# Attention kernel: index scores as three products of 64 rows on two halves of TensorE's array, with a new order of VectorE's work

## Chip, cores and metric

The kernel runs on one core of one Trainium2 chip. The metric is the device time of one execution of the whole program in microseconds (us); smaller is better. Engines: TensorE (PE, with its weight loads shown apart as PEld), VectorE (DVE), ScalarE (ACT), GpSimd (POOL) and SyncE (SP), which only issues DMAs here.

## What is computed

One macaron layer on x of 4 x 2048 x 256: half a feed-forward block, sparse attention, half a feed-forward block. The change touches the attention alone, whose reference is, cut to what matters:

```python
iq = (x @ w_iq.T + b_iq).reshape(B, S, 4, 64)
ik = x @ w_ik.T + b_ik
iw = x @ w_iw.T + b_iw
head_scores = jax.nn.relu(jnp.einsum('bqhd,bkd->bhqk', iq, ik))
index_scores = jnp.einsum('bhqk,bqh->bqk', head_scores, iw)
_, top_idx = jax.lax.top_k(index_scores, 64)
attn_bias = jnp.where(mask_of(top_idx), 0.0, -jnp.inf)
logits = jnp.einsum('bqd,bkd->bqk', Q, K) * scale + attn_bias
attn_out = jnp.einsum('bqk,bkd->bqd', softmax(logits), V)
```

Each query keeps the 64 keys with the best index scores, and the softmax runs over those.

## The kernel before

The program has three phases: the first feed-forward block with all projections, the attention, and the second feed-forward block. Operands of matrix products are held as a high part and a low part of type fp32r, whose sum is the fp32 value, so that one fp32 product becomes three products of parts (high x high, low x high, high x low; the helper `three`, L1529 to L1533).

The attention (`attention_phase`, L1315) works on 64 tiles of 128 queries, 16 for each of 4 batches, against the batch's 2048 keys. For a tile the steps are, with the names that the rows below use:

- Index scores: 8 units, numbered 0 to 7, one for each head and each half of the keys (1024 keys, two PSUM banks of 512). `score_unit` (L1535) puts a unit into one of the two buffers of `zp`; unit n waits until ScalarE has read unit n-2.
- ScalarE takes the relu of each unit (`relus`, L1660) and weights two heads (L1667). GpSimd adds the heads up in `u` (L1766 to L1777), VectorE adds the last head and gets `sc` (L1809).
- Selection on VectorE: 64 MAX8 over groups of 32 keys into `cand` (L1817), then 8 rounds of MAX8 and MATCH_REPLACE8 on the candidates (`round_best` L1836, `round_taken` L1841).
- Check of the selection: ScalarE marks the keys left out (`left`, L1686) and the tops (L1692), a small product on TensorE counts them (`pt<-ones,cnt`, L1592), ScalarE turns the count into `redo` (L1697), and VectorE reads `redo` before it masks.
- Logits: four banks of 512 keys with 6 products each (`lp`, L1531 to L1533). VectorE masks each bank (`pr<-lp,left`, L1877) and takes the negated maximum (`nm`, L1883). ScalarE takes the exponentials of the whole tile at once (`pr<-pr,nm`, L1678).
- Values: for each of four quarters, four transposes (`pt<-ident,pr`, L1558), the high part by ScalarE (`pTh`, L1674), the low part by VectorE (`pTl`, L1801), and 12 products (`op`, L1531 to L1533).

The order on each engine is written out by hand in the functions `tile` of TensorE (L1595), ScalarE (L1699) and VectorE (L1913); there is no scheduler, each engine works its list in order and waits on semaphores. Three tiles are in work at once: while VectorE selects for tile i, TensorE computes units of tile i+1, logits and check of tile i-1 and values of tile i-2. With the units as numbers, L0 to L3 for the banks of logits, T0 to T3 and V0 to V3 for the quarters of transposes and values, TensorE's round of one tile is:

0 1, L0, T0, L1, 2, T1, 3, V0, T2, 4, V1, T3, 5 6, V2, check, V3, 7, L2, L3, and again 0 1.

A unit before the change: the index keys lie in `ik` with the high part in rows 0 to 63 and the low part in rows 64 to 127, and the queries' high (and low) part is stored twice, in both halves of the rows. So one product over 128 rows gives high x (high + low) and a second one low x (high + low): four products of parts, in two instructions for each bank.

```python
for k in range(2):
    keys = slice(half * HALF + k * KN, half * HALF + (k + 1) * KN)
    for part in range(2):
        ins = pe.matmul(zp[:, n % 2, k * KN:(k + 1) * KN], iq[parity][:, part, head, :], ik[:, keys],
                        start=(part == 0), stop=(part == 1))
```

Of the kernel before, what the change touches and what calls it, by code (L numbers as in the profile page):

```python
# [14 lines left out]
P = 128  # L15
# [39 lines left out]
def sb(ctx, nc, name, shape, dt=FP32):  # L55
    return ctx.enter_context(nc.sbuf_tensor(name, shape, dt))
# [10 lines left out]
def f32(ap):  # L67

    return ap.bitcast(FP32)


def macaron_kernel(nc, d):


    d.kT = nc.dram_tensor("kT_scratch", [2, DC, P, ROWS], FP32).ap()
    d.qT = nc.dram_tensor("qT_scratch", [NT, P, 2, DC, P], FP32).ap()
    d.v = nc.dram_tensor("v_scratch", [2, P, NT, D], FP32).ap()
    d.ik = nc.dram_tensor("ik_scratch", [2, ID, ROWS], FP32).ap()
    d.iq = nc.dram_tensor("iq_scratch", [NT, 2, ID, IH, P], FP32).ap()
    d.iw = nc.dram_tensor("iw_scratch", [P, NT, IH], FP32).ap()  # L80
    d.x1 = nc.dram_tensor("x1_scratch", [ROWS, D], FP32).ap()
    d.x2 = nc.dram_tensor("x2_scratch", [ROWS, D], FP32).ap()

    with ExitStack() as outer:

        w = Tensors()
        w.w1h = sb(outer, nc, "w1h", [P, DC, F], FP32R)
        w.w1l = sb(outer, nc, "w1l", [P, DC, F], FP32R)
        w.w2h = sb(outer, nc, "w2h", [P, FC, D], FP32R)
        w.w2l = sb(outer, nc, "w2l", [P, FC, D], FP32R)  # L90
        w.wrh = sb(outer, nc, "wrh", [P, DC, E], FP32R)
        w.wrl = sb(outer, nc, "wrl", [P, DC, E], FP32R)
        w.b1c = sb(outer, nc, "b1c", [P, FC])
        w.b2b = sb(outer, nc, "b2b", [P, D])
        w.ident = sb(outer, nc, "ident", [P, P])
        w.mhalf = sb(outer, nc, "mhalf", [P, RT])
        w.epsilon = sb(outer, nc, "epsilon", [P, RT])
        w.ik = sb(outer, nc, "ik", [P, SEQ], FP32R)
        w.iq = sb(outer, nc, "iq", [P, 2, IH, P], FP32R)
        w.iw = sb(outer, nc, "iw", [P, 2, IH])  # L100
        w.ik_loaded = [sem(outer, nc, f"att_ik{half}_loaded") for half in range(2)]
        w.iq_loaded = [sem(outer, nc, f"att_iq{parity}_loaded") for parity in range(2)]
        w.iw_loaded = [sem(outer, nc, f"att_iw{parity}_loaded") for parity in range(2)]
        with ExitStack() as proj:
            w.wqkh = sb(proj, nc, "wqkh", [P, DC, 2 * D], FP32R)
            w.wqkl = sb(proj, nc, "wqkl", [P, DC, 2 * D], FP32R)
            w.wiqh = sb(proj, nc, "wiqh", [P, DC, D], FP32R)
            w.wiql = sb(proj, nc, "wiql", [P, DC, D], FP32R)
            w.wikh = sb(proj, nc, "wikh", [P, DC, ID], FP32R)
            w.wikl = sb(proj, nc, "wikl", [P, DC, ID], FP32R)  # L110
            w.wvwh = sb(proj, nc, "wvwh", [P, DC, D + IH], FP32R)
            w.wvwl = sb(proj, nc, "wvwl", [P, DC, D + IH], FP32R)
            w.bqkc = sb(proj, nc, "bqkc", [P, 2 * DC])
            w.biqc = sb(proj, nc, "biqc", [P, DC])
            w.bikc = sb(proj, nc, "bikc", [ID, 1])
            w.bvw = sb(proj, nc, "bvw", [P, D + IH])
            ffn_project_phase(nc, d, w)
        attention_phase(nc, d, w)
        ffn_phase(nc, d, w, "c", d.x2, d.out)


def ffn_project_phase(nc, d, w):
# [6 lines left out]
    with ExitStack() as ctx:  # L129
# [165 lines left out]
        def _(sp):  # L295
# [69 lines left out]
            def load_first_index():  # L365

                for half in range(2):
                    for part in range(2):
                        sp.dma_start(f32(w.ik[part * ID:(part + 1) * ID, half * HALF:(half + 1) * HALF]),
                                     d.ik[part, :, half * HALF:(half + 1) * HALF]).then_inc(w.ik_loaded[half], 16)  # L370
                    if half == 0:
                        for a in range(2):
                            sp.dma_start(f32(w.iq[a * ID:(a + 1) * ID, :, :, :]),
                                         d.iq[0:1, :, :, :, :].rearrange("t part d h q -> (t d) part h q")
                                         ).then_inc(w.iq_loaded[0], 16)
                for tile in range(2):
                    sp.dma_start(w.iw[:, tile, :], d.iw[:, tile:tile + 1, :].rearrange("p t h -> p (t h)")
                                 ).then_inc(w.iw_loaded[tile], 16)
# [936 lines left out]
def attention_phase(nc, d, w):  # L1315
# [13 lines left out]
    with ExitStack() as ctx:  # L1329
# [80 lines left out]
        def _(sp):  # L1410
# [4 lines left out]
                return not isinstance(g, int) or g > 0  # L1415

            def load_ik(b, half):
                row = at(b * SEQ + half * HALF)
                if positive(b):
                    sp.wait_ge(z_done, at(b * TB * NU - NU + (half + 1) * (NU // 2)))  # L1420
                for part in range(2):
                    sp.dma_start(f32(ik[part * ID:(part + 1) * ID, half * HALF:(half + 1) * HALF]),
                                 d.ik[part, :, bass.ds(row, HALF)]).then_inc(ik_loaded[half], 16)

            def load_k(b, quarters):
                for n in quarters:
# [100 lines left out]
        def _(pe):  # L1527
# [7 lines left out]
            def score_unit(i, n, parity):  # L1535

                head, half = UNITS[n]
                if n == 0:
                    pe.wait_ge(iq_loaded[parity], (i // 2 + 1) * 32)
                if n % (NU // 2) == 0:  # L1540
                    pe.wait_ge(ik_loaded[half], (i // TB + 1) * 32)
                if not isinstance(i, int) or i > 0 or n > 1:
                    pe.wait_ge(relu_set, i * NU + n - 1)
                for k in range(2):
                    keys = slice(half * HALF + k * KN, half * HALF + (k + 1) * KN)
                    for part in range(2):
                        ins = pe.matmul(zp[:, n % 2, k * KN:(k + 1) * KN], iq[parity][:, part, head, :], ik[:, keys],  # L1547
                                        start=(part == 0), stop=(part == 1))
                ins.then_inc(z_done, 1)

            def transposes(i, c):
# [42 lines left out]

            def tile(i, parity):  # L1595

                if live(i + 1):
                    score_unit(i + 1, 0, 1 - parity)
                    score_unit(i + 1, 1, 1 - parity)
# [26 lines left out]
                    check(i - 1)  # L1626
                if live(i - 2):
                    values(i - 2, 3)
                if live(i + 1):
                    score_unit(i + 1, 7, 1 - parity)  # L1630
                if live(i - 1):
                    logits(i - 1, 1 - parity, (2,))
                    logits(i - 1, 1 - parity, (3,))

            pe.wait_ge(const_set, 7)
            tile(-1, 1)
# [13 lines left out]
        def _(act):  # L1650
# [47 lines left out]

            def tile(i, parity):  # L1699
                if live(i - 2):  # L1700
                    exponentials(i - 2, parity)
                if live(i + 1):
                    relu(i + 1, 0)
# [16 lines left out]
                    high(i - 2, 3)  # L1720
                if live(i - 1):
                    compare_tops(i - 1)
                    left_out(i - 1, sc[:, 1 - parity, :])
                    check_result(i - 1)
                if live(i + 1):
                    relu(i + 1, 5)
                    weight(i + 1, 2, 1, 1 - parity)
                    relu(i + 1, 6)
                    weight(i + 1, 1, 1, 1 - parity)
                    relu(i + 1, 7)  # L1730

            act.wait_ge(const_set, 7)
            tile(-1, 1)
# [55 lines left out]
        def _(dve):  # L1789
# [123 lines left out]
            def tile(i, parity):  # L1913
# [12 lines left out]
                if live(i - 2):  # L1926
                    low(i - 2, 3)
                if live(i):
                    groups = group_best(mine, range(16, 52))
                if live(i - 1):  # L1930
                    checked(i - 1, sc[:, 1 - parity, :])
                    mask(i - 1, (0,))
                    mask(i - 1, (1,))
                if live(i):
                    groups = group_best(mine, range(52, 64))
                    n = round_best(0, groups)
                    n = round_taken(0, n)
                if live(i - 1):
                    mask(i - 1, (2,))
                    mask(i - 1, (3,))  # L1940
                    negative_maximum(i - 1)
                if live(i):
                    n = round_best(1, n)
                    n = round_taken(1, n)
                    n = round_best(2, n)
                    n = round_taken(2, n)
                    n = round_best(3, n)
                    later = best_of_later_ranks(groups)
                if live(i - 2):
                    inverse = inverse_sum(i - 2, parity)  # L1950
                if live(i):
                    n = round_taken(3, n)
                    n = round_best(4, n)
                    n = round_taken(4, n)
                    n = round_best(5, n)
                    n = round_taken(5, n)
                if live(i - 1):
                    low(i - 1, 0)
                if live(i - 2):
                    output(i - 2, inverse)  # L1960
                if live(i):
                    n = round_best(6, max(n, later))
                    n = round_taken(6, n)
                if live(i - 1):
                    low(i - 1, 1)
# [65 lines left out]
```

## Time and profile before

| | |
|---|---|
| median of 3 runs | 2521.64 us (2520.17 to 2522.27) |
| profiled execution, its own time | 2519.64 us |
| span of the profiled execution | 2517.8 us |
| TensorE busy in the span | 2410.5 us (96%) |
| VectorE busy | 2013.0 us (80%) |
| ScalarE busy | 1722.1 us (68%) |
| GpSimd busy | 1400.2 us (56%) |
| mean granted TensorE clock | 0.987 |

The profile is one execution. Its span runs from the first to the last instruction; the time of the execution also holds the 1.8 us around it. The span has three parts that the slices of the profile show: up to about 700 us the first block and the projections, from there to about 2080 us the attention, and then the second block. A busy TensorE in the profile is one whose records overlap without a gap; the distance from one start to the next tells what a product costs in a row.

### The profile page before, as it was taken

Reading aid. Unit: us, or ns where it says so; the run is one execution under the profiler, and the core shown is the slowest. Engines: PE = TensorE matmul, PEld = TensorE weight load, DVE = VectorE, ACT = ScalarE, POOL = GpSimd, SP = SyncE. Lnnn points to the kernel's source line nnn. Section 1 sums busy time; section 2 is a strip of 40 time slices with the busy share of each in tenths; the row PEclk is TensorE's granted clock in tenths of the full one; section 3 lists DMA queues with packets and bytes.
Section 4 is the critical chain, followed back from the end, with each engine's and each line's share of the span. In section 5 each row is a group of like instructions: output and inputs, shape, how many; then the busy total and the mean of one; then the engine's idle time right before and its main releaser. Section 6 shows DMA issues by size and latency. Waiting matters only on the chain. (4 is left out here: it accounts for less than half of the span.)

```text
span 2517.8 us, 51887 instructions
## 1 busy us (share of the span) xinstructions
PE 2410.5 (96%) x14316; PEld 2044.0 (81%) x14316; DVE 2013.0 (80%) x8829; ACT 1722.1 (68%) x2267; POOL 1400.2 (56%) x914
## 2 busy tenths in 40 slices
PE   7999999999859999999999999999999987999999
PEld 6888888787638888888888888888888866888888
DVE  6777777777648999999999999999999974666675
ACT  5454545454458899989999999999999953434342
POOL 3224242333468888888888888888888840000000
PEclk9999999999979999999999999999999998999999
DMA  4356574747771111341112511125211101121121
GB/s 127 82 161 166 146 183 130 193 125 199 188 222 50 51 50 50 100 150 50 50 50 67 183 50 50 50 58 162 80 50 50 50 21 57 59 67 58 59 65 42
DMA packets 222991, 239.52 MB, mean 95 GB/s; under 512 B 34784, under 2 KB 167904, under 8 KB 222944
## 3 DMA queue, kind: packets, MB, share of 16 engines
q1 hardware_dynamic: 222944, 238.96, 33.5%
q8 instruction: 21, 0.34, 0.1%
q14 instruction: 26, 0.21, 0.0%
HBM read 142.30 MB, written 96.60 MB: 95 GB/s over the span
## 5 line engine op out<-in xcount | busy, mean ns | idle before, releaser
L1660 ACT ACTIVATE relus<-zp 128x1024 f32<-128x1024 f32 x512 | 513.1, 1017 | 28.4 <-PE zp L1547 24.1
L1817 DVE MAX8 cand<-sc 128x8 f32<-128x32 f32 x4096 | 401.6, 184 | 0.1
L1777 POOL TENSOR_TENSOR u<-u,relus 128x1024 f32<-128x1024 f32 x127 | 306.0, 2409 | 18.2
L1772 POOL TENSOR_TENSOR u<-u,relus 128x1024 f32<-128x1024 f32 x127 | 305.5, 2405 | 18.2
L1769 POOL TENSOR_TENSOR u<-u,tie 128x1024 f32<-128x1024 f32 x127 | 306.0, 2409 | 10.6
L1547 PE MATMUL zp<-ik,iq 128*128 128x512 f32 x1024 | 280.5, 406 | 29.1 <-POOL tie L1753 21.8
L1667 ACT ACTIVATE relus<-relus,iw 128x1024 f32<-128x1024 f32 x256 | 295.3, 1154 | 12.2
L1531 PE MATMUL op<-v,pTh 128*128 128x256 f32 x1024 | 295.4, 288 | 0.1
L1533 PE MATMUL op<-v,pTh 128*128 128x256 f32 x1024 | 287.3, 281 | 0.0
L1532 PE MATMUL op<-v,pTl 128*128 128x256 f32 x1024 | 287.2, 280 | 0.0
L1547 PE MATMUL zp<-ik,iq_odd 128*128 128x512 f32 x1024 | 278.7, 404 | 3.2 <-ACT relus L1660 3.2
L1547 PEld LDWEIGHTS zp<-ik,iq 128*128 128x128 f32 x1024 | 185.7, 191 | 66.7 <-POOL tie L1753 22.0
L1801 DVE TENSOR_TENSOR pTl<-pt,pTh 128x512 fp32r<-128x512 f32 x256 | 176.4, 689 | 79.1 <-ACT pTh L1674 75.7
L1207 POOL TENSOR_TENSOR vec<-mvc,epsilon 128x4 f32<-128x4 f32 x16 | 4.5, 284 | 400.7 <-DVE mvc L1236 400.7
L1547 PEld LDWEIGHTS zp<-ik,iq_odd 128*128 128x128 f32 x1024 | 183.9, 189 | 39.7 <-ACT relus L1660 3.3
L1531 PE MATMUL lp<-kT,qT 128*128 128x512 f32 x512 | 209.3, 409 | 1.6 <-DVE mx L1877 1.5
L1533 PE MATMUL lp<-kT,qT 128*128 128x512 f32 x512 | 202.0, 395 | 0.0
L1532 PE MATMUL lp<-kT,qT 128*128 128x512 f32 x512 | 201.9, 394 | 0.0
L1531 PEld LDWEIGHTS op<-v,pTh 128*128 128x128 f32 x1024 | 193.3, 189 | 10.6 <-issue 0.3
L1532 PEld LDWEIGHTS op<-v,pTl 128*128 128x128 f32 x1024 | 193.6, 189 | 7.7
L1533 PEld LDWEIGHTS op<-v,pTh 128*128 128x128 f32 x1024 | 193.2, 189 | 0.0
L1877 DVE CUSTOM_DVE_ANT_0 pr<-lp,left 128x512 f32<-128x512 f32 x256 | 171.6, 687 | 15.0 <-issue 13.3
(214 smaller groups left out, 6679.8 us busy)
## 6 DMA issues: line engine op xcount, KB each, us to landing
iq<-iq_scratch SPq DMA_DIRECT2D x64, 256.0 KB, 3.8
qT<-qT_scratch SPq DMA_DIRECT2D x64, 256.0 KB, 2.6
kT<-kT_scratch SPq DMA_DIRECT2D x64, 256.0 KB, 4.6
iq_odd<-iq_scratch SPq DMA_DIRECT2D x64, 256.0 KB, 3.7
v<-v_scratch SPq DMA_DIRECT2D x32, 512.0 KB, 6.0
xaa<-in_x SPq DMA_DIRECT2D x16, 512.0 KB, 3.4
xra<-in_x SPq DMA_DIRECT2D x16, 512.0 KB, 6.3
csa<-in_cs_t SPq DMA_DIRECT2D x16, 512.0 KB, 6.2
```

The source lines that it names most:

```text
L1531: pe.matmul(to, lh, rh, start=start, stop=False)
L1532: pe.matmul(to, ll, rh, start=False, stop=False)
L1533: return pe.matmul(to, lh, rl, start=False, stop=stop)
L1547: ins = pe.matmul(zp[:, n % 2, k * KN:(k + 1) * KN], iq[parity][:, part, head, :], ik[:, keys], start=(part == 0), stop=(part == 1))
L1660: act.activation(relus[:, head, keys], zp[:, n % 2, :], ACT.Relu).then_inc(relu_set, 1)
L1667: act.activation(relus[:, head, keys], relus[:, head, keys], ACT.Copy, scale=iw[:, parity, head:head + 1]).then_inc(weighted, 1)
L1769: pool.tensor_tensor(u[:, keys], u[:, keys], tie[:], ALU.add).then_inc(pool_step, 1)
L1772: pool.tensor_tensor(u[:, keys], u[:, keys], relus[:, 2, keys], ALU.add).then_inc(pool_step, 1)
L1777: pool.tensor_tensor(u[:, keys], u[:, keys], relus[:, 1, keys], ALU.add).then_inc(u_set, 1)
L1801: dve.tensor_tensor(pTl[:, c % 2, :], pt[:], f32(pTh[:, c % 2, :]), ALU.subtract).then_inc(ptl_set, 1)
L1817: n = step(dve.max(ranks[:, g, :], quads[:, g // (BLOCK // GRP), g % (BLOCK // GRP), :, :]))
L1877: dve.tensor_tensor_reduce(out=pr[:, keys], in0=lp[:, n % 2, :], in1=left[:, keys], scale=SCALE, scalar=TAKEN, op0=ALU.subtract, op1=ALU.m ...
```

## The change

The three edits, cut to their core. The index keys are stored otherwise: `ik` now holds the first 512 keys of each half in rows 0 to 63 and the other 512 in rows 64 to 127, with high and low part side by side:

```diff
-        w.ik = sb(outer, nc, "ik", [P, SEQ], FP32R)
+        w.ik = sb(outer, nc, "ik", [P, 2, 2, KN], FP32R)
...
-                for part in range(2):
-                    sp.dma_start(f32(ik[part * ID:(part + 1) * ID, half * HALF:(half + 1) * HALF]),
-                                 d.ik[part, :, bass.ds(row, HALF)]).then_inc(ik_loaded[half], 16)
+                for a in range(2):
+                    row = at(b * SEQ + half * HALF + a * KN)
+                    sp.dma_start(f32(ik[a * ID:(a + 1) * ID, :, half, :]),
+                                 d.ik[:, :, bass.ds(row, KN)].rearrange("t d n -> d t n")).then_inc(ik_loaded[half], 16)
```

A unit is now three pairs of products over 64 rows, one of a pair on rows 0 to 63 of the array into the first bank and one on rows 64 to 127 into the second; low x low is no longer computed:

```diff
-                for k in range(2):
-                    keys = slice(half * HALF + k * KN, half * HALF + (k + 1) * KN)
-                    for part in range(2):
-                        ins = pe.matmul(zp[:, n % 2, k * KN:(k + 1) * KN], iq[parity][:, part, head, :], ik[:, keys],
-                                        start=(part == 0), stop=(part == 1))
+                for part_q, part_k in ((0, 0), (1, 0), (0, 1)):
+                    for a in range(2):
+                        rows = slice(a * ID, (a + 1) * ID)
+                        ins = pe.matmul(zp[:, n % 2, a * KN:(a + 1) * KN], iq[parity][rows, part_q, head, :],
+                                        ik[rows, part_k, half, :], start=(part_q + part_k == 0), stop=(part_k == 1))
```

In the lists of TensorE and ScalarE the cut between one call of `tile` and the next is put elsewhere; the round itself stays as it was. In VectorE's list single steps are moved:

```diff
-                    groups = group_best(mine, range(16, 52))
+                    groups = group_best(mine, range(16, 48))
...
-                    groups = group_best(mine, range(52, 64))
+                    groups = group_best(mine, range(48, 64))
                     n = round_best(0, groups)
-                    n = round_taken(0, n)
...
                 if live(i):
+                    n = round_taken(0, n)
                     n = round_best(1, n)
+                if live(i - 2):
+                    inverse = inverse_sum(i - 2, parity)
...
                     n = round_best(5, n)
-                    n = round_taken(5, n)
                 if live(i - 1):
                     low(i - 1, 0)
+                if live(i):
+                    n = round_taken(5, n)
+                    n = round_best(6, max(n, later))
                 if live(i - 2):
                     output(i - 2, inverse)
-                    n = round_best(6, max(n, later))
```

TensorE, where V3 ends and unit 7 and the logits follow, at the start of the loop over pairs of tiles. Before:

```order
1098 L1532 MATMUL op<-v,pTl 128x256
1099 L1533 MATMUL op<-v,pTh 128x256
1100 L1547 MATMUL zp<-ik,iq 128x512 x4
1101 L1531 MATMUL lp<-kT,qT 128x512
1102 L1532 MATMUL lp<-kT,qT 128x512
```

And of the change:

```order
1098 L1533 MATMUL op<-v,pTl 128x256
1099 L1534 MATMUL op<-v,pTh 128x256
1100 L1642 UNCONDITIONAL_BRANCH
1101 L1642 ISA
1102 L1548 MATMUL zp<-ik,iq 128x512 x6
1103 L1576 ISA
1104 L1578 ISA
1105 L1580 ISA
1106 L1532 MATMUL lp<-kT,qT 128x512
```

The unit is six products where it was four, between the same neighbours, and the loop's branch stands ahead of it now instead of behind L3.

VectorE, in the first tile of the loop, from the groups between the masks of banks 1 and 2 to the first rounds. Before:

```order
658 L1817 MAX cand<-sc 128x8 x12
659 L1836 MAX best<-cand 128x8
660 L1841 MATCH_REPLACE cand<-best,cand 128x64
661 L1875 REGISTER_ALU
662 L1876 MEMSET dve_gate 1x1
663 L1877 ISA pr,mx<-lp,left 128x512
...
670 L1883 TENSOR_REDUCE nm<-mx 128x1
671 L1836 MAX best<-cand 128x8
672 L1841 MATCH_REPLACE cand<-best,cand 128x64
```

And of the change:

```order
658 L1819 MAX cand<-sc 128x8 x16
659 L1838 MAX best<-cand 128x8
660 L1877 REGISTER_ALU
661 L1878 MEMSET dve_gate 1x1
662 L1879 ISA pr,mx<-lp,left 128x512
...
669 L1885 TENSOR_REDUCE nm<-mx 128x1
670 L1843 MATCH_REPLACE cand<-best,cand 128x64
671 L1838 MAX best<-cand 128x8
672 L1889 RECIPROCAL rinv_t<-rsum_t 128x1
673 L1843 MATCH_REPLACE cand<-best,cand 128x64
```

Four groups now stand behind the first two masks instead of ahead of them, and the first MATCH_REPLACE of the rounds stands behind the last mask and `nm` instead of ahead of the mask of bank 2.

## Rows read from the trace of the kernel before

**Rows 1.** The page, busy tenths of the span in 40 equal slices.

```profile
PE   7999999999859999999999999999999987999999
```

**Rows 2.** Busy us (instructions) of the engines in one stretch of the attention; last: clock, DMA share, GB/s.

```profile
1200.00:1400.00 200.00, 200.00 (x1186) 171.13 (x1185) 182.23 (x1018) 180.72 (x221) 171.37 (x96) 1.00 0.23 64
```

**Rows 3.** The exponentials, all 64: min/median/max ns, first and last start.

```profile
L1678 ACT ACTIVATE pr<-pr,nm x64: 2001/2010/2018, 761.2 to 2076.3; 128x2048 f32<-128x2048 f32 x64
```

**Rows 4.** Timeline of TensorE, T3 to the check: start, us, engine, line, tiles, count.

```profile
1400.40 0.60 PE L1558 MATMUL pt<-ident,pr 128*128 128x128 f32 x4
1400.75 2.10 PE L1547 MATMUL zp<-ik,iq_odd 128*128 128x512 f32 x8
...
1403.98 0.28 PE L1533 MATMUL op<-v,pTh 128*128 128x256 f32 x1
1404.19 0.19 PE L1592 MATMUL pt<-ones,cnt 128*1 128x1 f32 x2
```

**Rows 5.** Timeline of TensorE, unit 7 to unit 4: the same columns.

```profile
1405.88 1.09 PE L1547 MATMUL zp<-ik,iq_odd 128*128 128x512 f32 x4
1406.81 0.39 PE L1531 MATMUL lp<-kT,qT 128*128 128x512 f32 x1
...
1409.56 2.01 PE L1547 MATMUL zp<-ik,iq 128*128 128x512 f32 x8
...
1412.84 0.66 PE L1558 MATMUL pt<-ident,pr 128*128 128x128 f32 x4
...
1414.72 1.09 PE L1547 MATMUL zp<-ik,iq 128*128 128x512 f32 x4
1415.65 0.60 PE L1558 MATMUL pt<-ident,pr 128*128 128x128 f32 x4
1416.00 1.17 PE L1547 MATMUL zp<-ik,iq 128*128 128x512 f32 x4
1417.01 0.28 PE L1531 MATMUL op<-v,pTh 128*128 128x256 f32 x1
...
1418.43 0.60 PE L1558 MATMUL pt<-ident,pr 128*128 128x128 f32 x4
1418.78 1.17 PE L1547 MATMUL zp<-ik,iq 128*128 128x512 f32 x4
```

**Rows 6.** Timeline of ScalarE in the same tile: the same columns.

```profile
1398.75 1.94 ACT L1660 ACTIVATE relus<-zp 128x1024 f32<-128x1024 f32 x2
1401.03 0.60 ACT L1674 ACTIVATE pTh<-pt 128x512 fp32r<-128x512 f32 x1 [0.34 <-PE pt L1558]
...
1401.83 1.99 ACT L1686 ACTIVATE left<-sc,tops 128x2048 uint8<-128x2048 f32 x1
...
1410.69 2.01 ACT L1678 ACTIVATE pr<-pr,nm 128x2048 f32<-128x2048 f32 x1 [0.85 <-DVE nm L1883]
```

**Rows 7.** Timeline of VectorE: the mask of bank 3.

```profile
1409.77 0.69 DVE L1877 CUSTOM_DVE_ANT_0 pr<-lp,left 128x512 f32<-128x512 f32 x1 [0.16 <-issue]
```

**Rows 8.** Timeline around the router's transposes, whose weights are 8 rows by 128 columns: products.

```profile
219.32 0.40 PE L451 MATMUL hpa<-xTla,w1h 128*128 128x512 f32 x1
219.65 0.41 PE L484 MATMUL rta<-ident,rsa 8*128 8x8 f32 x4
219.99 0.50 PE L449 MATMUL hpa<-xTha,w1h 128*128 128x512 f32 x1
220.32 0.40 PE L450 MATMUL hpa<-xTha,w1l 128*128 128x512 f32 x1
```

**Rows 9.** The weight loads there.

```profile
219.09 0.19 PEld L451 LDWEIGHTS hpa<-xTla,w1h 128*128 128x128 f32 x1
219.64 0.32 PEld L484 LDWEIGHTS rta<-ident,rsa 8*128 8x128 f32 x4 [0.37 <-issue]
```

**Rows 10.** Timeline of products with 8 columns, followed by full ones.

```profile
215.12 0.39 PE L451 MATMUL rpa<-xTla,wrh 128*8 128x512 f32 x1
215.35 0.39 PE L449 MATMUL hpa<-xTha,w1h 128*128 128x512 f32 x1
```

More of the change, by code:

```diff
@@ L367, in load_first_index @@
                 for half in range(2):
-                    for part in range(2):
-                        sp.dma_start(f32(w.ik[part * ID:(part + 1) * ID, half * HALF:(half + 1) * HALF]),
-                                     d.ik[part, :, half * HALF:(half + 1) * HALF]).then_inc(w.ik_loaded[half], 16)
+                    for a in range(2):
+                        keys = slice(half * HALF + a * KN, half * HALF + (a + 1) * KN)
+                        sp.dma_start(f32(w.ik[a * ID:(a + 1) * ID, :, half, :]),
+                                     d.ik[:, :, keys].rearrange("t d n -> d t n")).then_inc(w.ik_loaded[half], 16)
                     if half == 0:
@@ L1417, in load_ik @@
             def load_ik(b, half):
-                row = at(b * SEQ + half * HALF)
                 if positive(b):
                     sp.wait_ge(z_done, at(b * TB * NU - NU + (half + 1) * (NU // 2)))
-                for part in range(2):
-                    sp.dma_start(f32(ik[part * ID:(part + 1) * ID, half * HALF:(half + 1) * HALF]),
-                                 d.ik[part, :, bass.ds(row, HALF)]).then_inc(ik_loaded[half], 16)
+                for a in range(2):
+                    row = at(b * SEQ + half * HALF + a * KN)
+                    sp.dma_start(f32(ik[a * ID:(a + 1) * ID, :, half, :]),
+                                 d.ik[:, :, bass.ds(row, KN)].rearrange("t d n -> d t n")).then_inc(ik_loaded[half], 16)
             def load_k(b, quarters):
@@ L1543, in score_unit @@
                     pe.wait_ge(relu_set, i * NU + n - 1)
-                for k in range(2):
-                    keys = slice(half * HALF + k * KN, half * HALF + (k + 1) * KN)
-                    for part in range(2):
-                        ins = pe.matmul(zp[:, n % 2, k * KN:(k + 1) * KN], iq[parity][:, part, head, :], ik[:, keys],
-                                        start=(part == 0), stop=(part == 1))
+                for part_q, part_k in ((0, 0), (1, 0), (0, 1)):
+                    for a in range(2):
+                        rows = slice(a * ID, (a + 1) * ID)
+                        ins = pe.matmul(zp[:, n % 2, a * KN:(a + 1) * KN], iq[parity][rows, part_q, head, :],
+                                        ik[rows, part_k, half, :], start=(part_q + part_k == 0), stop=(part_k == 1))
                 ins.then_inc(z_done, 1)
@@ L1595, in tile @@
             def tile(i, parity):
+                if live(i):
+                    score_unit(i, 7, parity)
+                if live(i - 2):
+                    logits(i - 2, parity, (2,))
+                    logits(i - 2, parity, (3,))
                 if live(i + 1):
@@ L1628, in tile @@
                     values(i - 2, 3)
[L1629 to L1633, printed above, removed]
             pe.wait_ge(const_set, 7)
@@ L1700, in tile @@
                 if live(i - 2):
+                    left_out(i - 2, sc[:, parity, :])
+                    check_result(i - 2)
+                if live(i):
+                    relu(i, 5)
+                    weight(i, 2, 1, parity)
+                    relu(i, 6)
+                    weight(i, 1, 1, parity)
+                    relu(i, 7)
+                if live(i - 2):
                     exponentials(i - 2, parity)
@@ L1722, in tile @@
                     compare_tops(i - 1)
[L1723 to L1730, printed above, removed]
             act.wait_ge(const_set, 7)
@@ L1942, in tile @@
                 if live(i):
+                    n = round_taken(0, n)
                     n = round_best(1, n)
+                if live(i - 2):
+                    inverse = inverse_sum(i - 2, parity)
+                if live(i):
                     n = round_taken(1, n)
+                    later = best_of_later_ranks(groups)
                     n = round_best(2, n)
@@ L1947, in tile @@
                     n = round_best(3, n)
[L1948 to L1951, printed above, removed]
                     n = round_taken(3, n)
@@ L1955, in tile @@
                     n = round_best(5, n)
-                    n = round_taken(5, n)
                 if live(i - 1):
                     low(i - 1, 0)
+                if live(i):
+                    n = round_taken(5, n)
+                    n = round_best(6, max(n, later))
                 if live(i - 2):
```

## The prediction

> **What bounds the kernel now.** I start with the slices: TensorE is at 9 tenths through the attention, from about 700 us to 2080 us [rows 1], and only there does the change act. The busy times of one stretch of 200 us say more: TensorE has no idle time at the full clock of 1.00, VectorE works 182.2 us, ScalarE 180.7 us and GpSimd 171.4 us [rows 2]. So TensorE bounds, but three other engines stand within 10 to 15% of it. The period follows from the exponentials, one for each tile: 64 of them start from 761.2 to 2076.3 us [rows 3], 1315.1 / 63 = 20.87 us a tile. I count 62 such periods for the sum; the first and last tiles are part fill and drain.
>
> Busy is not the same as the longest way, so I read one round on three engines for who lets whom go. Two stretches of TensorE already end with a wait on others:
>
> - From unit 0 to T0: L3 gives way to units 0 and 1 at 1409.56, T0 starts at 1412.84 [rows 5]. In between VectorE masks bank 3 at 1409.77 [rows 7], ScalarE starts the exponentials at 1410.69 after an idle 0.85 [rows 6], and 1410.69 + 2.01 = 1412.70 plus the reading of the accumulator is just when T0 starts. Whatever units 0 and 1 save here, T0 does not start earlier.
> - From T3 to the check: T3 starts at 1400.40, the check at 1404.19 [rows 4]. ScalarE takes T3's high part at 1401.03 and `left` from 1401.83 to 1403.82 [rows 6]. The last product of V2 starts at 1403.98, a product of values costs (1418.43 - 1417.01) / 12 = 0.118 [rows 5], so TensorE would be free at 1404.10. Units 5 and 6 can give 0.1 at most. I take nothing.
>
> Units 7, 2, 3 and 4 lie on the closed way T3, `left`, check, V3, 7, L2, L3, mask, exponentials, T0 to T3. Of these, 2, 3 and 4 have a limit too: ScalarE ends its relus at 1398.75 + 1.94 = 1400.69 and waits 0.34 for T3 [rows 6], so T3 may come 0.34 earlier and no more.
>
> **The change, part by part.**
>
> *Products.* Four products of 512 columns cost 1406.81 - 1405.88 = 0.93 us, 0.2325 each [rows 5]. If the two of a pair run side by side, three pairs are three steps of 0.2325, 0.70 us: a unit loses 0.233. No row shows two products side by side; the case that they do not is a rival. Weights are then loaded six times instead of four, two for each 0.2325; the products of values load theirs every 0.118, which just fits.
>
> *Lag of the second one.* The second product of a pair can start at once, or one step of load and product later, 0.118. A run of units that ends with it gives the array free that much later. The ends are 0 and 0.118 a run; no row is nearer to one of them, and I take 0.06.
>
> *Borders.* TensorE changes between full products and ones on 64 rows twice in each of six runs (7; 0 1; 2; 3; 4; 5 6). The nearest rows are the router's transposes with 8 rows [rows 8, 9]. A full product starts at 219.32, the first of these at 219.65: 0.33 where 0.23 is usual, so 0.10 to get in. Their weights are loaded at 219.64, 0.32 behind the start of the product before, where a usual load starts together with it (the load for the product of 219.32 at 219.09, one product earlier). On the way out the full product of 219.99 is followed at 220.32, 0.10 again. Leaving transposes costs some of this already: unit 3, behind T1, takes 1417.01 - 1416.00 = 1.01 against 0.93. And full products behind ones of 8 columns cost nothing, 215.35 - 215.12 = 0.23 [rows 10]. So getting in is 0.10, getting out between 0 and 0.10, where I take 0.05; into units 3 and 4, which follow transposes, only 0.02 is new. The whole range of a border is 0 to 0.16, the latter being a full product's 0.40 less the 0.23 to the next start, the array run empty [rows 8].
>
> The Trainium skill, "TensorEngine Tiling (Array Packing)", Key Properties, says that changing the tiling mode, not just the tile, drains the engine. Rows 8 show 0.10 of the 0.16 that this would cost; by the rule the sum comes out as in the rival on drains below.
>
> *Sum of the way.* Units 7 and 2: 0.233 - 0.06 - 0.10 - 0.05 = 0.02 each. Units 3 and 4: 0.233 - 0.06 - 0.02 - 0.05 = 0.10 each. Together 0.25 us a tile (0.22 of it in units 2 to 4, under their limit of 0.34). Times 62: **15 us less**.
>
> *VectorE's order.* The masks of banks 0 and 1 come four MAX8 earlier, and the one MATCH_REPLACE is out of the way of bank 2. The work is the same; VectorE is 9% idle [rows 2], and L2 starts 0.93 after unit 7 with no wait worth naming. Priced at nothing; cover is those idle 1.8 us a tile. If VectorE came late, the mask of bank 3 would be late by as much, but the work that is now behind it was ahead of it.
>
> *Cuts between the tiles.* The loops' branches move: ScalarE's from ahead of the exponentials, where 0.85 of idle time hides it, to ahead of `left`, on the way. Between 0 and 0.85 every other tile, 0 to 0.42 a tile; I take 0, as the exponentials follow the mask of bank 3 by 0.92 us, which mask and maximum fill.
>
> *DMAs.* SP issues as many loads of `ik` and as many bytes, twice for each half in a batch, in pieces half as long. Nothing waits for them at a full TensorE; 0, with 4 batches at most a few us.
>
> The profiled execution took 2519.6 us, so 2504; the median of the runs is 2 us above that execution, so **2506 us**. A measurement of this kernel tells 0.2%, 5 us, from no change.
>
> **Rivals.**
>
> 1. *No lag, cheap borders; ScalarE becomes the bound.* With no lag, units 7 and 2 give 0.08 and 3 and 4 give 0.16, units 2 to 4 reach the 0.34: 0.42 a tile, 26 us, 2496. With free borders as well 7 gives 0.23, with 0.34 and 0.1 from units 5 and 6: 0.67, 42 us, 2480. For it: rows 10, where a change of columns is free. Against: rows 9, where the weights aren't loaded ahead. The Trainium skill, "TensorE: Matmul & The Clock Gate", Part 3 (Measured speedup vs the span model), gives each further tile of a pack about 4 ns, which is the case without lag.
> 2. *Borders and lag eat the gain.* With a lag of 0.118 and the other prices as taken, units 7 and 2 lose 0.03 to 0.04 each and 3 and 4 gain 0.045: 0.02 a tile, within 1 us of no change. 2521.
> 3. *Slower by drains.* The array runs empty at each change of rows. Place: the borders of units 7, 2, 3 and 4. Price 0.16 each way and 0.118 of lag: 7 and 2 lose 0.118 + 0.32 - 0.233 = 0.205 each, 3 and 4, with half of it paid by the transposes on the one side, 0.118 + 0.24 - 0.233 = 0.125 each. 0.66 a tile, 41 us, 2563. It decides from borders of about 0.1 on both sides: then with the full lag the sum is 0.18, 11 us, 2533. For it: rows 8 and 9 show both borders dearer than nothing. Against: they show 0.10, not 0.16.
> 4. *Not side by side.* Six products in a row: 6 x 0.2325 = 1.40 instead of 0.93, 8 units, 3.7 us a tile, 231 us, 2753. Nothing in this trace excludes it.
>
> **Chances.** My forecast 0.33 (2498 to 2516); rival 1 0.18; rival 2 0.19, which is the chance of no change; rival 3, from 2533 to 2563, 0.25; rival 4 0.05. So faster 0.51, same 0.19, slower 0.30. The range goes from rival 1's end, 2480, to rival 3's, 2563; left out are rival 4 and what lies beyond the two ends.
>
> **What would show it.** In the timeline of TensorE: the distance from the first to the second product of a pair (0 to 0.12) and from pair to pair (0.23); a lone unit from V3 to L2 at 0.91 against 0.93 before, unit 3 at 0.91 against 1.01; a weight load of 64 rows that starts with the product before it or 0.1 behind it. Units 0 and 1 shorter, with T0 waiting the more for `pr`. A period of 20.6 by the exponentials. ScalarE's wait for T3 down from 0.34 to 0.1. I would be wrong if a unit took 1.1 or more, if pairs were 0.46 apart, or if the stretches from L3 to T0 and from T3 to the check got shorter by more than 0.1.

## The result, and the profile after

The changed kernel takes 2548.6 us in the median of 4 runs (2546.9 to 2550.4), against 2520.9 us: a ratio of 1.011 with the interval 1.0092 to 1.0127. It is slower by 28 us, where 15 us less was forecast.

The page of the changed kernel, as [rows 1], and the stretch that answers to [rows 2]:

```profile
PE 2436.2 (96%) x15340; PEld 1921.9 (75%) x15340; DVE 2008.4 (79%) x8829; ACT 1724.3 (68%) x2267; POOL 1395.6 (55%) x914
...
PE   7999999999669999999999999999999987999999
```

```profile
1200.00:1400.00 200.00, 200.00 (x1314) 149.99 (x1315) 177.63 (x1038) 177.02 (x217) 168.39 (x95) 1.00 0.20 53
```

TensorE still has no idle time in the attention at its full clock, while the others do less in 200 us than before (VectorE 177.6 for 182.2, ScalarE 177.0 for 180.7): each round takes longer, and TensorE makes it so. The exponentials, as [rows 3], give the period: 757.8 to 2106.2 is 1348.4 / 63 = 21.40 us a tile for 20.87.

```profile
L1679 ACT ACTIVATE pr<-pr,nm x64: 2001/2009/2014, 757.8 to 2106.2; 128x2048 f32<-128x2048 f32 x64
```

TensorE's timeline in one round, as [rows 4, 5], and two small pieces of it by themselves: the products of values right behind unit 3, and unit 2 seen through three narrow windows, which show the starts of its three pairs. A view of a window joins all records of one line that touch it. In the first, x2 is one pair; it is 0.50 us long in all, no longer than one of its products, so the two start together. In the second, x4 is the second pair with the third; the third view shows the last pair alone.

```profile
1400.73 0.39 PE L1534 MATMUL lp<-kT,qT 128*128 128x512 f32 x1
1401.04 1.67 PE L1548 MATMUL zp<-ik,iq_odd 64*128 64x512 f32 x12
1402.64 0.50 PE L1532 MATMUL lp<-kT,qT 128*128 128x512 f32 x1
...
1404.23 0.66 PE L1559 MATMUL pt<-ident,pr 128*128 128x128 f32 x4
...
1405.66 0.39 PE L1533 MATMUL lp<-kT,qT 128*128 128x512 f32 x1
1405.89 0.40 PE L1534 MATMUL lp<-kT,qT 128*128 128x512 f32 x1
1406.22 0.96 PE L1548 MATMUL zp<-ik,iq_odd 64*128 64x512 f32 x6
1407.11 0.66 PE L1559 MATMUL pt<-ident,pr 128*128 128x128 f32 x4
1407.70 0.96 PE L1548 MATMUL zp<-ik,iq_odd 64*128 64x512 f32 x6
...
1410.11 0.60 PE L1559 MATMUL pt<-ident,pr 128*128 128x128 f32 x4
1410.64 0.96 PE L1548 MATMUL zp<-ik,iq_odd 64*128 64x512 f32 x6
...
1413.05 0.60 PE L1559 MATMUL pt<-ident,pr 128*128 128x128 f32 x4
1413.58 1.66 PE L1548 MATMUL zp<-ik,iq_odd 64*128 64x512 f32 x12
...
1416.78 0.19 PE L1593 MATMUL pt<-ones,cnt 128*1 128x1 f32 x2
...
1418.55 0.96 PE L1548 MATMUL zp<-ik,iq_odd 64*128 64x512 f32 x6
1419.45 0.50 PE L1532 MATMUL lp<-kT,qT 128*128 128x512 f32 x1
1419.78 0.39 PE L1533 MATMUL lp<-kT,qT 128*128 128x512 f32 x1
```

```profile
1408.59 0.38 PE L1532 MATMUL op<-v,pTh 128*128 128x256 f32 x1
1408.82 0.28 PE L1533 MATMUL op<-v,pTl 128*128 128x256 f32 x1
1408.93 0.28 PE L1534 MATMUL op<-v,pTh 128*128 128x256 f32 x1
```

```profile
1406.22 0.50 PE L1548 MATMUL zp<-ik,iq_odd 64*128 64x512 f32 x2
```

```profile
1406.56 0.63 PE L1548 MATMUL zp<-ik,iq_odd 64*128 64x512 f32 x4
```

```profile
1406.79 0.40 PE L1548 MATMUL zp<-ik,iq_odd 64*128 64x512 f32 x2
```

The weight loads around unit 2, T1 and unit 3, to be read beside these:

```profile
1405.66 0.19 PEld L1534 LDWEIGHTS lp<-kT,qT 128*128 128x128 f32 x1
1406.22 0.53 PEld L1548 LDWEIGHTS zp<-ik,iq_odd 64*128 64x128 f32 x6 [0.36 <-issue]
1407.11 0.42 PEld L1559 LDWEIGHTS pt<-ident,pr 128*128 128x128 f32 x4 [0.37 <-issue]
1407.70 0.53 PEld L1548 LDWEIGHTS zp<-ik,iq_odd 64*128 64x128 f32 x6 [0.17 <-issue]
1408.59 0.19 PEld L1532 LDWEIGHTS op<-v,pTh 128*128 128x128 f32 x1 [0.36 <-issue]
```

What is to be seen:

- **The pairs do run side by side.** Twelve products of units 0 and 1 take 1402.64 - 1401.04 = 1.60 us, where eight full ones took 1.86. The pairs of unit 2 start at 1406.22, 1406.56 and 1406.79, and the two of a pair start together to within the 0.01 us that the view shows; there is no lag.
- **Every change of rows costs twice**, once by a late start and once by a weight load that shows. The last product of L1 starts at 1405.89, unit 2 at 1406.22: 0.33 where 0.23 is usual, so 0.10. Its first weights are loaded at 1406.22 too, not at 1405.89; so the second pair comes 0.34 behind the first instead of 0.23, another 0.105. On the way out it is the same: T1 starts 0.32 behind the third pair, and L2, behind unit 7, starts its first two products at 1419.45 and 1419.78, 0.33 apart. The first two products of values behind unit 3 stand 1408.82 - 1408.59 = 0.23 apart and the next 0.11, the usual 0.12 within the view.
- A lone unit lasts 0.89 us until the next product starts: three pairs of 0.2325, its own exposed load of 0.105, and the 0.09 by which its follower starts late. Outside of it lie the 0.10 of its own late start and the 0.10 of the follower's exposed load. That is 0.70 + 0.40 = 1.10 in all for 0.93 before, 0.17 more.
- T1, T2 and T3 last 0.59, 0.53 and 0.53 until the next unit starts, for 0.35 before [rows 5].

The same as a mean over the tiles between 1300 and 1900 us (27 or 28 of them). Each number is worked out from the trace: the distance from the first start of a stretch to the first start of the next one, in us.

| stretch | before | after |
|---|---|---|
| V3 | 1.516 | 1.606 |
| unit 7 | 0.928 | 0.892 |
| L2 L3 | 2.778 | 2.956 |
| units 0 1 | 1.857 | 1.597 |
| L0 | 1.463 | 1.592 |
| T0, L1 | 1.887 | 1.984 |
| unit 2 | 0.928 | 0.892 |
| T1 | 0.354 | 0.586 |
| unit 3 | 1.010 | 0.893 |
| V0 | 1.414 | 1.522 |
| T2 | 0.355 | 0.530 |
| unit 4 | 1.007 | 0.893 |
| V1 | 1.413 | 1.528 |
| T3 | 0.355 | 0.529 |
| units 5 6 | 1.932 | 1.595 |
| V2, check | 1.669 | 1.778 |
| one tile | 20.87 | 21.38 |

The eight units are 0.90 us shorter in sum (7.66 to 6.76), their neighbours 1.41 us longer. The difference, 0.51 us, times 62 is 32 us, against 28 measured. In the profiled execution 3.4 us come back ahead of the first exponentials, which begin at 757.8 instead of 761.2; this is not shown to be the units' doing, as in two of the other runs with the new units, below, the first exponentials begin at 759.6 and 761.7. ScalarE, as [rows 6], waits for T2 and T3 now:

```profile
1402.08 2.01 ACT L1679 ACTIVATE pr<-pr,nm 128x2048 f32<-128x2048 f32 x1 [1.01 <-DVE nm L1885]
...
1410.75 0.60 ACT L1675 ACTIVATE pTh<-pt 128x512 fp32r<-128x512 f32 x1 [0.24 <-PE pt L1559]
...
1413.69 0.60 ACT L1675 ACTIVATE pTh<-pt 128x512 fp32r<-128x512 f32 x1 [0.51 <-PE pt L1559]
...
1414.48 1.99 ACT L1687 ACTIVATE left<-sc,tops 128x2048 uint8<-128x2048 f32 x1
```

### The profile page after: what moved, and what is told of

The parts are those of the page before. It is cut to its first block and busy times, and to the rows that moved or that the text cites. A ratio compares the mean times of both kernels' runs of the same rounds, so it can differ in the third digit from the quotient of the medians.

```text
span 2547.7 us, 53904 instructions
## 1 busy us (share of the span) xinstructions
PE 2436.2 (96%) x15340; PEld 1921.9 (75%) x15340; DVE 2008.4 (79%) x8829; ACT 1724.3 (68%) x2267; POOL 1395.6 (55%) x914
## 5 line engine op out<-in xcount | busy, mean ns | idle before, releaser
L1532 PE MATMUL op<-v,pTh 128*128 128x256 f32 x1024 | 314.1, 307 | 1.0 <-issue 0.9
L1534 PE MATMUL op<-v,pTh 128*128 128x256 f32 x1024 | 287.8, 281 | 0.0
L1548 PE MATMUL zp<-ik,iq 64*128 64x512 f32 x1536 | 234.0, 423 | 30.3 <-POOL tie L1755 21.2
L1548 PE MATMUL zp<-ik,iq_odd 64*128 64x512 f32 x1536 | 230.2, 418 | 5.0 <-ACT relus L1661 5.0
L1532 PE MATMUL lp<-kT,qT 128*128 128x512 f32 x512 | 221.6, 433 | 1.8 <-DVE mx L1879 1.7
L1534 PE MATMUL lp<-kT,qT 128*128 128x512 f32 x512 | 203.0, 397 | 0.0
L1548 PEld LDWEIGHTS zp<-ik,iq 64*128 64x128 f32 x1536 | 131.7, 187 | 94.2 <-issue 41.3
L1533 PE MATMUL lp<-kT,qT 128*128 128x512 f32 x512 | 202.4, 395 | 0.0
L1675 ACT ACTIVATE pTh<-pt 128x512 fp32r<-128x512 f32 x256 | 153.2, 598 | 67.6 <-PE pt L1559 65.2
```

Source lines behind the costliest of these rows:

```text
L1532: pe.matmul(to, lh, rh, start=start, stop=False)
L1533: pe.matmul(to, ll, rh, start=False, stop=False)
L1534: return pe.matmul(to, lh, rl, start=False, stop=stop)
L1548: ins = pe.matmul(zp[:, n % 2, a * KN:(a + 1) * KN], iq[parity][rows, part_q, head, :], ik[rows, part_k, half, :], start=(part_q + part_k ...
```

## The experiments

Theory after the result: the loss is in TensorE's changes between full products and products on 64 rows, about 0.20 us each, 12 of them a tile. Rivals: VectorE's new order costs a part; or each unit on 64 rows costs by itself, wherever it stands. Each ratio below is to the kernel before on the same chip. Where a time is set against the changed kernel's 2548.6 us, the two can be from different chips; the kernel before took between 2519.7 and 2521.4 us in all these series.

**The order without the units.** The changed kernel with the units and the layout of `ik` as before:

```diff
-                for part_q, part_k in ((0, 0), (1, 0), (0, 1)):
-                    for a in range(2):
...
+                for k in range(2):
+                    keys = slice(half * HALF + k * KN, half * HALF + (k + 1) * KN)
+                    for part in range(2):
```

> The changed kernel with the units and the layout of ik as before: only VectorE's order and the cuts between the tiles are changed. Theory (the loss is in TensorE's changes between full products and products on 64 rows): nothing is left of it, 2521 us within 3. Rival (VectorE's new order, or ScalarE's loop branch ahead of left, costs a part): 2526 us or more, up to the whole of 2549.

2519.3 us, ratio 0.9995 (0.9986 to 1.0004). Neither VectorE's order nor the moved loop branches cost anything.

**The units without the order.** The changed kernel with VectorE's `tile` as before:

```diff
-                    groups = group_best(mine, range(16, 48))
+                    groups = group_best(mine, range(16, 52))
...
```

> The changed kernel with VectorE's order as before. Theory: the time of the changed kernel, 2549 us within 4, since TensorE bounds and not VectorE. Rival (VectorE's new order costs): 2540 us or less. Third way (the new order was needed for the new units): 2555 us or more.

2552.4 us, ratio 1.0131 (1.0116 to 1.0147); the changed kernel's 1.011 has an interval that overlaps this one. TensorE's stretches are the same to 0.01 us. The units carry the whole loss; the new order of VectorE's work doesn't add to it.

**More changes of rows.** Unit 1 behind L0, in both kernels; the products stay the same:

```diff
                     score_unit(i + 1, 0, 1 - parity)
-                    score_unit(i + 1, 1, 1 - parity)
                 if live(i - 1):
                     logits(i - 1, 1 - parity, (0,))
+                if live(i + 1):
+                    score_unit(i + 1, 1, 1 - parity)
```

> The changed kernel with unit 1 behind L0 instead of ahead of it, so that one run of two units becomes two runs of one: two more changes of rows in each tile, the same products. Theory (0.20 us for each change, of which T0's wait of 0.1 us swallows a part): 0.3 us a tile, 19 us more, 2560 to 2574 us. Rival (a change costs little, the loss is inside the units): 2549 us within 4.

> The same move in the kernel before, where all products are full: unit 1 behind L0. Both theories: no change, 2521 us within 4. If it is slower too, the move itself costs (unit 1 late for ScalarE), and the run with 64 rows says less.

The changed kernel goes to 2561.8 us (1.0162, 1.0146 to 1.0177), 13 us more, at the low end of what was expected; the kernel before stays at 2522.0 (1.0007, 0.9998 to 1.0016). The period rises by 0.205 us, 21.375 to 21.58. Unit 6 behind V2 instead of ahead of it, by the same kind of edit:

> The changed kernel with unit 6 behind V2 instead of ahead of it: two more changes of rows in a tile, at a place where TensorE waits for nobody. Theory (a change between full products and 64 rows costs 0.20 us, whole where nothing swallows it): 0.4 us a tile, 25 us more than the changed kernel, 2568 to 2578 us. Rival (the 0.2 a tile that splitting units 0 and 1 cost is all that two changes cost): 12 to 15 us, 2562 us.

> The same move in the kernel before, all products full: 2520 us within 4 by both theories.

2564.4 us (1.0178, 1.0161 to 1.0195) and 2521.6 us (1.0005, 0.9995 to 1.0015). Here 25 us were expected and 16 came; the period rises by 0.23 us, not 0.40, nearer to the rival's 12 to 15 us. The stretches say why. The check starts 0.09 late behind V2 in the kernel before and in the changed one. With a unit on 64 rows ahead of it nothing is added to this (unit 6 to check 0.897 us, a lone unit's usual length, which holds 0.09 of late start already), and V3's first product has its load exposed behind the check in every kernel. So one of the two new changes falls on a border that was paid, as it does with T0's wait in the other split. A split costs 0.2 us here, the price of one full change.

**Fewer changes of rows.** T1 ahead of unit 2, so that 2 and 3 are one run, in both kernels:

```diff
                     logits(i - 1, 1 - parity, (1,))
-                if live(i + 1):
-                    score_unit(i + 1, 2, 1 - parity)
                 if live(i - 2):
                     transposes(i - 2, 1)
                 if live(i + 1):
+                    score_unit(i + 1, 2, 1 - parity)
                     score_unit(i + 1, 3, 1 - parity)
```

> The changed kernel with T1 ahead of unit 2, so that units 2 and 3 make one run: 5 runs of units instead of 6. Theory: from the stretches of the changed kernel, unit 2 + T1 + unit 3 with the end of L1 before it, 1.57 + 0.89 + 0.59 + 0.89, become 1.48 + 0.53 + 1.60, 0.34 us less, 21 us, 2528 us; up to 2538 if T1 waits for VectorE's low part of quarter 0. Rival (the loss is inside the units): 2549 us or more.

> The same move in the kernel before, all products full. Theory: nothing to gain, 2521 us, or up to 10 us more if T1 then waits for the low part of quarter 0. Rival: the same. It tells what the move costs by itself.

2555.6 us (1.0138, 1.0121 to 1.0155), 7 more than the changed kernel where 21 fewer were expected; and 2543.6 us (1.0092, 1.0075 to 1.0108) in the kernel before. T1 now waits for VectorE's low part, more than I had allowed for: L1 lasts 1.83 us in both kernels until T1 starts, for 1.57 and 1.48. The waits of the first (us in 600 us, times, longest):

```profile
PEld pt L1559 <- DVE pTl L1802: 17.5, 28, 0.6
```

The move costs 23 us by itself. What it leaves between old and new units is 12 us instead of 28. T1 behind unit 3 instead:

```diff
                     score_unit(i + 1, 2, 1 - parity)
-                if live(i - 2):
-                    transposes(i - 2, 1)
-                if live(i + 1):
                     score_unit(i + 1, 3, 1 - parity)
+                if live(i - 2):
+                    transposes(i - 2, 1)
```

> The changed kernel with T1 behind unit 3 instead of between 2 and 3: units 2 and 3 are one run, and T1 doesn't have to wait for VectorE's low part of quarter 0. Theory: unit 2 + T1 + unit 3 + V0 fall from 0.89 + 0.59 + 0.89 + 1.52 to 1.60 + 0.45 + 1.41, 0.43 us a tile; ScalarE now waits for T1 and may take 0.1 of it back. 20 to 27 us less than the changed kernel, 2522 to 2529 us. Rival (changes of rows cost little): 2549 us or more, as T1 is later.

> The same move in the kernel before, all products full. Theory: 2520 us, or up to 10 us more if ScalarE then bounds, since it waits for a later T1.

2558.4 us (1.0156, 1.0139 to 1.0173) and 2564.7 us (1.0182, 1.0165 to 1.0199). My expectation fell: I had looked at ScalarE alone, but quarter 1's high and low part are late with T1, and T2 waits for them (V0 lasts 1.66 until T2 starts in both; V1 lasts 1.78 until T3 with the new units and 1.84 with the old). The waits of the old units in this order:

```profile
ACT pTh L1673 <- PE pt L1558: 32.4, 56, 0.9
...
PEld pt L1558 <- DVE pTl L1800: 18.4, 56, 0.5
```

These two orders aren't of use, and the gain of a join can't be read in their times. They say one thing: where waits on other engines set the pace, the new units are no longer slower than the old ones.

**Inside a unit.** All three products of rows 0 to 63 first, then those of 64 to 127:

```diff
-                for part_q, part_k in ((0, 0), (1, 0), (0, 1)):
-                    for a in range(2):
+                for a in range(2):
+                    for part_q, part_k in ((0, 0), (1, 0), (0, 1)):
```

> The changed kernel with a unit's three products on rows 0 to 63 ahead of its three on rows 64 to 127, the same six products. Theory (TensorE starts products in the program's order, and two run side by side only where they follow each other): only the third and the fourth run side by side, 5 steps of 0.2325 us instead of 3, 0.465 us a unit, 3.7 us a tile, 230 us more, about 2780 us. Rival (it finds the other half's products by itself): 2549 us.

2554.8 us in a single run, 6 more than the changed kernel. The theory's part on the program's order fell, as 230 us more were expected: the six products of unit 2 still take 0.89 us (0.90 in the mean of all units), and a narrow window around its start shows two at once, 0.51 us long in all.

```profile
1409.48 0.40 PE L1534 MATMUL lp<-kT,qT 128*128 128x512 f32 x1
1409.81 0.96 PE L1548 MATMUL zp<-ik,iq_odd 64*128 64x512 f32 x6
1410.70 0.55 PE L1559 MATMUL pt<-ident,pr 128*128 128x128 f32 x3
```

```profile
1409.81 0.51 PE L1548 MATMUL zp<-ik,iq_odd 64*128 64x512 f32 x2
```

Four pairs instead of three, low x low added:

```diff
-                for part_q, part_k in ((0, 0), (1, 0), (0, 1)):
+                for part_q, part_k in ((0, 0), (1, 0), (0, 1), (1, 1)):
```

> The changed kernel with low x low added, four pairs a unit instead of three. Theory (a pair costs 0.2325 us beside the fixed cost of a run's two changes): 8 x 0.2325 = 1.86 us a tile, 62 tiles, 115 us more, 2655 to 2665 us. Rival (weight loads, two for each pair, or other engines bound the pairs): less than 100 us or more than 130 us above 2549.

2652.4 us in a single run, 104 us more, 3 us below the range that was expected. A lone unit grows from 0.892 to 1.129, 0.237 for a pair; the period grows by 1.68 and not by 8 x 0.237 = 1.90, mostly since T0's wait goes (L0 lasts 1.486 for 1.592, and T0 0.353 for 0.411). So a pair costs its 0.23, and what a lone unit has above three of them is not in the pairs.

**Where the units stand.** Two units of eight on 64 rows, in the kernel before, from a second copy of the keys' second half; once units 5 and 6, which are one run, once units 4 and 7, which are two:

```diff
+                if n in (5, 6) and (not isinstance(i, int) or i > 0):
+                    for part_q, part_k in ((0, 0), (1, 0), (0, 1)):
+                        for a in range(2):
+                            rows = slice(a * ID, (a + 1) * ID)
+                            ins = pe.matmul(zp[:, n % 2, a * KN:(a + 1) * KN], iq[parity][rows, part_q, head, :],
+                                            ik2[rows, part_k, :], start=(part_q + part_k == 0), stop=(part_k == 1))
+                else:
```

> The kernel before, with units 5 and 6 alone (one run of two, behind T3 and ahead of V2) as pairs of products on 64 rows, from a second copy of the index keys' second half; all other units full, VectorE's order as before. Theory (0.23 us saved a unit, 0.20 us for each change of rows, a part of which transposes and check pay already): from the stretches before and after, 1.93 + T3 0.355 + V2 1.50 become 1.595 + 0.53 + 1.61, 0.05 us a tile less, 3 us, 2514 to 2520 us. Rival (each unit on 64 rows carries a share of the loss, 29 us for 8 units): 2 units, 7 us more, 2527 us.

> The same with units 4 and 7 instead, which are runs of one. Theory: unit 4 and its neighbours cost 1.007 + 0.355 + 1.413 before and 0.893 + 0.53 + 1.53 after, 0.18 more; unit 7 with V3 and L2 0.93 + 1.52 + 2.78 and 0.89 + 1.61 + 2.88, 0.15 more: 0.33 us a tile, 20 us, 2536 to 2544 us. Rival: 2 units, 7 us more, 2527 us, the same as with units 5 and 6.

2517.1 us, ratio 0.9984 (0.9975 to 0.9993), and 2543.5 us, ratio 1.0088 (1.0074 to 1.0102), both where the theory put them. The same number of units on 64 rows is 4 us faster in one run and 22 us slower in two. The stretches, found as above:

| stretch | before | 5 6 on 64 rows | 4 and 7 on 64 rows |
|---|---|---|---|
| T3 | 0.355 | 0.529 | 0.354 |
| units 5 6 | 1.932 | 1.586 | 1.940 |
| V2 | 1.499 | 1.614 | 1.499 |
| T2 | 0.355 | 0.355 | 0.529 |
| unit 4 | 1.007 | 1.008 | 0.895 |
| V1 | 1.413 | 1.411 | 1.526 |
| V3 | 1.516 | 1.520 | 1.607 |
| unit 7 | 0.928 | 0.931 | 0.905 |
| L2 L3 | 2.778 | 2.801 | 2.874 |
| one tile | 20.87 | 20.84 | 21.22 |

Two units in a run leave 0.057 us from T3 to the check, 3.786 to 3.729, while units 4 and 7 lose 0.18 and 0.16 with their neighbours. The first kernel has the lowest ratio of the study, faster than the kernel before, if by little.

## Why the prediction was wrong, point by point

- *What bounds the kernel*: right for TensorE and the period. Of the two stretches said to end with a wait on others, one does: from L3's last product to T0 it is 1404.23 - 1400.73 = 3.50 us, 3.52 before, whatever units 0 and 1 save. The other doesn't. The check's late start, which I took for a wait on `left`, stays 0.09 behind V2 in the kernel before, the changed one and those with two units on 64 rows, and in the one with four pairs too, where `left` is done 0.68 us ahead of the check instead of 0.27. With units 5 and 6 on 64 rows the stretch from T3 to the check does shrink, by 0.057 us.
- *Products*: right. The two of a pair run side by side, 0.23 a pair.
- *Lag of the second one*: taken as 0.06, it is nil. The Trainium skill's "TensorE: Matmul & The Clock Gate", Part 3, has about 4 ns for a further tile, and the trace agrees, with both products of unit 2's first pair at 1406.22. This error was on the side of too slow.
- ***Borders***: the step that failed. It put 0.10 on the way in, 0.05 on the way out, and 0.02 into units behind transposes. The runs show 0.20 on the way in, 0.20 on the way out (0.15 where transposes follow), and 0.20 behind transposes too: 0.175 of it in T2 or T3, and 0.025 more in the unit's own first load. I had seen in [rows 9] that the weights aren't loaded ahead, but priced only the later start, 0.10. The load that is then exposed, 0.105, shows one product later, in the distance from the first to the second, and in the router's run of four small transposes there is no such distance of full length to see it in. On the way out I halved what [rows 8] showed as 0.10, by [rows 10], which are a change of columns and not of rows. And [rows 8] held more than that 0.10, which is the exposed load of the way out alone. A narrow window at the end of the four small transposes shows the last two of them and the full product behind:

```profile
219.79 0.26 PE L484 MATMUL rta<-ident,rsa 8*128 8x8 f32 x2
219.99 0.50 PE L449 MATMUL hpa<-xTha,w1h 128*128 128x512 f32 x1
```

One such transpose lasts 0.20, so the last one starts at 219.85, 0.06 behind the one before it, and the full product comes another 0.13 behind: 0.07 late, besides the 0.10.

- *What the transposes had paid already*: nothing. The 0.02 into units 3 and 4 rested on unit 3's 1.01 against 0.93 behind T1. The first products of unit 3 before the change, again from narrow windows:

```profile
1416.00 0.48 PE L1547 MATMUL zp<-ik,iq 128*128 128x512 f32 x1
1416.32 0.40 PE L1547 MATMUL zp<-ik,iq 128*128 128x512 f32 x1
```

T1 is 0.60 long in all [rows 5], and one transpose 0.27, so they stand (0.60 - 0.27) / 3 = 0.11 apart. Four cost 0.44, but the unit starts 0.35 behind the first. It starts 0.08 early and takes 0.08 longer to its second product; together 1416.32 - 1415.65 = 0.67, as four transposes and one product cost without any border.

- *Sum of the way*: with the measured prices unit 7 has -0.233 + 0.40 = 0.17 more (0.15 by the stretches) where 0.02 less stood, unit 2 about 0.12 more where 0.02 less stood, units 3 and 4 0.17 and 0.18 more where 0.10 less stood (T2, unit 4 and V1 together 2.775 before and 2.951 after). By the table's stretches these four come to 0.61. The runs of two give a little back, 0.05 each at units 0 1 and at units 5 6, and 0.51 is left.
- *VectorE's order* and *cuts between the tiles*: nothing, as taken (2519.3 us with both and the old units).
- *Signs*: none of the three that were to show the forecast wrong came. A unit took 0.89 and not 1.1, pairs stood 0.23 apart, and the two stretches shrank by 0.02 and 0.05. They looked at the units themselves and at two stretches with waits, and the loss lay with the neighbours of the units; the period, 21.40 for 20.6, and ScalarE's wait for T3, 0.51 where 0.1 was forecast, told it.
- *Rivals*: 1 and 2 didn't happen, as each change costs 0.20, and 4 didn't, as the pairs run side by side. Rival 3 happened in its place and direction, with the range 2533 to 2563 around 2548.6, but not with its parts: the lag is nil and the border dearer than its 0.16. The Trainium skill, "TensorEngine Tiling (Array Packing)", Key Properties, says that changing the tiling mode drains the engine; the trace agrees that each change costs, 0.20 us, of which a start 0.10 late and a load 0.105 exposed. I had given it 0.25 and the forecast 0.33.

Not shown is what in the array makes a border cost 0.10 before the load. A run of more than two units in the steady part was not tried.

## What to carry to other kernels

Two products on 64 rows run side by side for the price of one, but each run of them between full products pays about 0.4 us for its two changes. With 0.23 us saved a unit here, a lone unit loses 0.17 and two in a run come out 0.05 ahead; what a longer run gains was not measured. So count the changes before the products, and put the small ones together. When a trace shows a load that wasn't ahead, look one instruction further for the time that it leaves exposed. And measure a border over the instructions on both sides of it, since a start that comes early can hide in the one what the other pays.

## What the runs showed of the hardware that was not expected

- Six products on 64 rows, written half by half, still ran two at a time: unit 2 took 0.89 us as with the pairs written one behind the other. The records don't name the half of a product. But if each had to wait for the one written ahead of it, only the third and the fourth could go together, which makes five steps of 0.23 or 1.16 us. So it is inferred, and not seen, that TensorE starts products of the second half of the rows ahead of two earlier ones of the first.
- A change of rows costs 0.20 us, in both directions. From 8 columns back to 128 nothing was paid [rows 10]. It isn't shown that columns never cost: the check, with 128 rows and 1 column, starts 0.09 late, and V3's first product behind it has its load exposed (V3 1.516 for V0's 1.414), in the kernel before as in the changed one.
- Ahead of the check a change of rows adds next to nothing, as the check's own border costs as much (the split of units 5 and 6).
